# First attention of a four-layer graph network: the head sums move from GpSimd to VectorE

## The edit

- GpSimd does nothing in the first attention after the maximum. The remainder `VF - high` goes to VectorE, the middle part of the bf16 split to ScalarE; ScalarE's order of `high`, `middle` and `abc` changes.
- ScalarE copies only the first of the three parts out of PSUM; VectorE adds the second and third straight from PSUM (`head_sums`, `neighbours`), and weighs, normalises and adds in seven steps (`head_step`) that are placed one after each of the mask units 6 to 12 of the next half.
- ScalarE prepares 12 instead of 10 of the 16 comparisons of a half.
- The adjacency tiles pass six buffers instead of four.
- The masks' diagonals are restored during the last half and before its sums; the statistics of the first eight tiles are taken before the last head's sums.

```diff
-ADJ_OF = [0, 1, 2, 0, 1, 3, 2, 0, 1, 3, 2, 0, 3, 2, 3, 2]
+ADJ_OF = [0, 1, 2, 5, 3, 0, 1, 2, 5, 0, 3, 1, 2, 5, 4, 2]
...
-BY_SCALAR = [j for j in range(T) if j % 8 not in (0, 3, 6)]
+BY_SCALAR = [j for j in range(T) if j % 4 != 0]
...
-            for v in range(T // VG):
-                pool.wait_ge(*at("g0.mid", v + 1))
-                own = VF[:, v * VG:(v + 1) * VG]
-                nc.gpsimd.tensor_tensor(own, own, VH[:, v * VG:(v + 1) * VG, :, 0, :], ALU.subtract).then_inc(S("g0.rest"), 1)
...
-            def mask_sums(first, last):
-                for t in range(first, last):
-                    pool.wait_ge(*at("g0.mask_copied", t + 1))
-                    slot = t if t < TH else (t - 4) % TH
-                    src = T1.rearrange("p b t s w -> p (b t s w)")[:, slot * 396:(slot + 1) * 396].rearrange(
-                        "p (h s w) -> p h s w", h=HEADS, s=PARTS)
-                    dst = RM[:, t, :, :]
-                    link(nc.gpsimd.tensor_tensor(dst, src[:, :, 0, :], src[:, :, 1, :], ALU.add))
-                    nc.gpsimd.tensor_tensor(dst, dst, src[:, :, 2, :], ALU.add).then_inc(S("g0.rm"), 1)
-            def head_out(h, ib):
-                n = HEADS * ib + h
-                pool.wait_ge(*at("g0.copied", n + 1))
-                tiles = slice(ib * TH, (ib + 1) * TH)
-                pool_ops = [
-                    (RS, T1[:, n % 2, :, 0, :], T1[:, n % 2, :, 1, :], ALU.add),
-                    (RS, RS, T1[:, n % 2, :, 2, :], ALU.add),
-                    (RD, RM[:, tiles, h, :], RS[:, :, FH + 1:], ALU.subtract),
-                    (RD, RD, AU[:, tiles, 4 + h:5 + h].to_broadcast([P, TH, FH + 1]), ALU.mult),
-                    (RE, RS[:, :, 0:FH + 1], AU[:, tiles, h:h + 1].to_broadcast([P, TH, FH + 1]), ALU.mult),
-                ]
-                if n:
-                    pool.wait_ge(*at("g0.rec", n))
-                for o, a, b, op in pool_ops:
-                    link(nc.gpsimd.tensor_tensor(o, a, b, op))
-                link(nc.gpsimd.tensor_tensor(RE, RE, RD, ALU.add))
-                nc.gpsimd.nop().then_inc(S("g0.weighed"), 1)
-                pool.wait_ge(*at("g0.rec", n + 1))
-                link(nc.gpsimd.tensor_tensor(RE[:, :, 0:FH], RE[:, :, 0:FH], RDEN[:, 0:TH].rearrange("p (t a) -> p t a", a=1).to_broadcast([P, TH, FH]), ALU.mult))
-                xs = X[:, tiles, h * FH:(h + 1) * FH]
-                link(nc.gpsimd.tensor_tensor(xs, xs, RE[:, :, 0:FH], ALU.add))
-                nc.gpsimd.nop().then_inc(S("g0.x_added"), 1)
-            mask_sums(0, TH)
-            mask_sums(TH, TH + 4)
-            head_out(0, 0)
-            mask_sums(TH + 4, T)
-            for n in range(1, 2 * HEADS):
-                head_out(n % HEADS, n // HEADS)
...
+            def high(v):
                 act.wait_ge(*at("g0.vf", v + 1))
                 nc.scalar.copy(VH[:, v * VG:(v + 1) * VG, :, 0, :], VF[:, v * VG:(v + 1) * VG]).then_inc(S("g0.high"), 1)
-                abc(3 * v + 4, 3 * v + 7)
+            def middle(v):
+                act.wait_ge(*at("g0.rest", v + 1))
+                nc.scalar.copy(VH[:, v * VG:(v + 1) * VG, :, 1, :], VF[:, v * VG:(v + 1) * VG]).then_inc(S("g0.mid"), 1)
+            high(0)
+            abc(4, 6)
+            high(1)
+            middle(0)
+            abc(6, 8)
+            high(2)
+            middle(1)
+            abc(8, 11)
+            high(3)
+            middle(2)
+            abc(11, 14)
+            middle(3)
+            abc(14, 16)
...
-            def mask_sums(first, last, slot, bank):
-                for t in range(first, last):
-                    act.wait_ge(*at("g0.mask_ps", t + 1))
-                    at_ = (slot + t - first) * 396
-                    nc.scalar.copy(T1.rearrange("p b t s w -> p (b t s w)")[:, at_:at_ + 396], PS[:, bank + t - first, 0:396]).then_inc(S("g0.mask_copied"), 1)
-            def head_sums(n):
+            act.wait_ge(*at("mask", 11))
+            act.wait_ge(*at("g0.nb", 1))
+            act.wait_ge(*at("g0.abc", HEADS * NC))
+            def first_neighbours(r):
+                bank = (0, 4, 4, 0)[r]
+                act.wait_ge(*at("g0.mask_ps", 4 * (r + 1)))
+                part = PS[:, bank:bank + 4, 0:396].rearrange("p b (h s w) -> p b h s w", h=HEADS, s=PARTS)
+                nc.scalar.copy(RM[:, 4 * r:4 * r + 4], part[:, :, :, 0, :]).then_inc(S("g0.rm"), 1)
+            def first_sums(n):
+                bank = 4 * (n % 2)
                 act.wait_ge(*at("g0.m1_used", (n + 1) * T))
-                for b in range(4):
-                    last = nc.scalar.copy(T1[:, n % 2, 2 * b:2 * b + 2, :, :].rearrange("p t s w -> p (t s w)"), PS[:, 4 * (n % 2) + b, 0:396])
-                last.then_inc(S("g0.copied"), 1)
-            act.wait_ge(*at("mask0", T))
-            act.wait_ge(*at("g0.nb", 1))
+                part = PS[:, bank:bank + 4, 0:396].rearrange("p b (t s w) -> p b t s w", t=2, s=PARTS)
+                nc.scalar.copy(RS[:, n % 2].rearrange("p (b t) w -> p b t w", t=2), part[:, :, :, 0, :]).then_inc(S("g0.rs"), 1)
             reach(4)
-            mask_sums(0, TH, 0, 0)
-            reach(len(BY_SCALAR) + 6)
-            act.wait_ge(*at("g0.rm", TH))
-            head_sums(0)
-            mask_sums(TH, TH + 4, 4, 4)
-            reach(2 * len(BY_SCALAR) + 6)
-            act.wait_ge(*at("g0.rm", TH + 4))
-            head_sums(1)
-            act.wait_ge(*at("g0.weighed", 1))
-            mask_sums(TH + 4, T, 0, 0)
-            act.wait_ge(*at("g0.rm", T))
-            for n in range(2, 2 * HEADS):
-                if n + 1 < 2 * HEADS:
-                    reach((n + 2) * len(BY_SCALAR))
-                act.wait_ge(*at("g0.weighed", n - 1))
-                head_sums(n)
+            first_neighbours(0)
+            first_neighbours(1)
+            for n in range(1, 2 * HEADS):
+                reach(n * len(BY_SCALAR) + 4)
+                first_sums(n - 1)
+                if n < 3:
+                    first_neighbours(n + 1)
+            reach(2 * HEADS * len(BY_SCALAR))
+            first_sums(2 * HEADS - 1)
...
-                for t in range(T):
-                    last = V.bn_stats(STATS[:, t, :], X[:, t, :])
-                    last.then_inc(S(f"{ph}.stats"), 1)
+                for t in range(TH if ph == "f0" else 0, T):
+                    V.bn_stats(STATS[:, t, :], X[:, t, :]).then_inc(S(f"{ph}.stats"), 1)
...
-            def middle(v):
+            def rest(v):
                 own = slice(v * VG, (v + 1) * VG)
                 dve.wait_ge(*at("g0.vf", v + 1))
                 dve.wait_ge(*at("g0.high", v + 1))
-                V.tensor_tensor(VH[:, own, :, 1, :], VF[:, own], VH[:, own, :, 0, :], ALU.subtract).then_inc(S("g0.mid"), 1)
+                V.tensor_tensor(VF[:, own], VF[:, own], VH[:, own, :, 0, :], ALU.subtract).then_inc(S("g0.rest"), 1)
             def low(v):
                 own = slice(v * VG, (v + 1) * VG)
+                dve.wait_ge(*at("g0.rest", v + 1))
                 dve.wait_ge(*at("g0.mid", v + 1))
-                dve.wait_ge(*at("g0.rest", v + 1))
                 V.tensor_tensor(VH[:, own, :, 2, :], VF[:, own], VH[:, own, :, 1, :], ALU.subtract).then_inc(S("g0.vh"), 1)
             weigh(0)
             weigh(1)
-            middle(0)
+            rest(0)
+            masks(7)
             weigh(2)
-            masks(8)
-            middle(1)
+            rest(1)
             low(0)
             weigh(3)
-            middle(2)
+            masks(8)
+            rest(2)
             low(1)
             masks(10)
-            middle(3)
+            rest(3)
             low(2)
             masks(12)
             low(3)
             masks(T)
             dve.wait_ge(*at("g0.abc", HEADS * NC))
-            def recip(n):
-                dve.wait_ge(*at("g0.weighed", n + 1))
-                V.reciprocal(RDEN[:, 0:TH], RE[:, :, FH]).then_inc(S("g0.rec"), 1)
+            def neighbours(r):
+                bank = (0, 4, 4, 0)[r]
+                dve.wait_ge(*at("g0.rm", r + 1))
+                part = PS[:, bank:bank + 4, 0:396].rearrange("p b (h s w) -> p b h s w", h=HEADS, s=PARTS)
+                sums = RM[:, 4 * r:4 * r + 4]
+                link(V.tensor_tensor(sums, sums, part[:, :, :, 1, :], ALU.add))
+                V.tensor_tensor(sums, sums, part[:, :, :, 2, :], ALU.add).then_inc(S("g0.mask_copied"), 4)
+                if r in (1, 3):
+                    dve.wait_ge(*at("g0.mask_copied", 4 * (r + 1)))
+            done = [0]
+            def step(ins):
+                done[0] = mark(ins)
+            def then():
+                dve.wait_ge(*at("dve_chain", done[0]))
+            def head_sums(n):
+                dve.wait_ge(*at("g0.rs", n + 1))
+                bank = 4 * (n % 2)
+                part = PS[:, bank:bank + 4, 0:396].rearrange("p b (t s w) -> p b t s w", t=2, s=PARTS)
+                sums = RS[:, n % 2].rearrange("p (b t) w -> p b t w", t=2)
```

(76 more changed lines are left out.)

## The computation

```python
def _L0_gnn_ref(adj, input, weights, biases, phis):      # N = 2048, HEADS = 4, F_HEAD = 32
    x_prime = jnp.einsum('nd,hdf->hnf', input, weights) + biases[:, None, :]
    s_src = jnp.einsum('hnf,hf->hn', x_prime, phi_src)
    s_dst = jnp.einsum('hnf,hf->hn', x_prime, phi_dst)
    S = jax.nn.leaky_relu(s_src[:, :, None] + s_dst[:, None, :], negative_slope=0.2)
    mask = adj.astype(jnp.float32) + jnp.eye(N, dtype=jnp.float32) > 0
    attention = jax.nn.softmax(jnp.where(mask[None, :, :], S, -1e9), axis=-1)
    h = jnp.einsum('hij,hjf->hif', attention, x_prime)
    return jnp.transpose(h, (1, 0, 2)).reshape(N, HEADS * F_HEAD)
...
x = x + _L0_gnn_ref(adj, _layernorm(x, axis=-1), ...)
x = x + _L0_ffn_ref(_layernorm(x, axis=-1)[None], ...)[0]    # 16 experts by route, 2 layers
x = x + _L1_gnn_ref(...)
...
```

## Where the time went without the edit

| | |
|---|---|
| time, median of 3 | 1075.68 us (1073.33 to 1077.4) |
| the profiled execution | 1073.73 us, span 1072.0 us, mean TensorE clock 0.863 |
| busy over the span | TensorE 815.4 us (76%), VectorE 616.6 (58%), ScalarE 408.3 (38%), GpSimd 293.2 (27%) |
| mask sums on TensorE begin | 60.08 us |
| first half's products begin | 91.7 us |
| VectorE's last mask unit ends | 252.6 us |
| attention marked done, statistics of the next stage begin | 265.8 us |
| first expert tile on TensorE | 289.35 us |

### One profiled run, no edit

How to read it: one execution, slowest core, us unless ns; L and a number is a source line. 1 busy time by engine, 2 the same in 40 slices (tenths; PEclk the granted TensorE clock), 3 DMA queues, 4 the chain that set the end, 5 groups by cost and what they waited for, 6 DMA issues and landing times.

```text
span 1072.0 us, 16046 instructions
## 1 busy us (share of the span) xinstructions
PE 815.4 (76%) x4933; PEld 602.7 (56%) x4933; DVE 616.6 (58%) x1734; ACT 408.3 (38%) x738; POOL 293.2 (27%) x389
## 2 busy tenths in 40 slices
PE   3778877763699579849999749948988817994797
PEld 2335666653499534436777534537977714443575
DVE  5985678876587456452333452655544464755565
ACT  1416556652366256203334210104544305630232
POOL 2133454455343100010000010665777710001000
PEclk9989998877799779956999958967999957996699
DMA  7649993799994000000000002136998420000001
GB/s 248 234 177 322 350 355 110 217 336 344 357 356 159 16 1 0 1 20 1 21 20 20 4 1 89 35 107 184 285 285 228 132 79 1 0 1 11 3 18 50
DMA packets 88704, 138.69 MB, mean 129 GB/s; under 512 B 11985, under 2 KB 35647, under 8 KB 86592
## 3 DMA queue, kind: packets, MB, share of 16 engines
q1 hardware_dynamic: 84032, 133.44, 38.8%
q0 software_dynamic: 4096, 4.25, 1.2%
q10 hardware_dynamic: 512, 0.20, 0.1%
HBM read 64.87 MB, written 77.15 MB: 132 GB/s over the span
## 4 chain that ended last, share of the span: by engine, by line
PE 57%; DVE 17%; POOL 9%; issue 6%; DMA 6%; ACT 4%; SPq 1%; POOLq 0%; ACTq 0%; DVEq 0%
PE ps L811 11%; PE ps L985 8%; PE ps L994 8%; PE ps L759 5%; PE ps L714 3%; POOL arena L553 3%; PE ps L827 3%; DMA y_by_token<-arena,x_normed 3%; PE ps L662 2%; PE ps L930 2%; PE ps L700 2%; PE ps L938 2%; DVE arena L1399 2%; PE ps L801 2%; DVE ln_stats L1264 2%
## 5 line engine op out<-in xcount | busy, mean ns | idle before, releaser
L714 PE MATMUL ps<-arena 128*128 128x198 bf16 (+1 forms) x1024 | 110.0, 266 | 38.6 <-DVE arena L1401 22.6
L1736 DVE SCALAR_TENSOR_TENSOR x_residual<-ps,arena,x_residual 128x128 f32<-128x128 f32 x256 | 72.1, 344 | 103.9 <-PE ps L994 103.9
L714 PEld LDWEIGHTS ps<-arena 128*128 128x128 bf16 x1024 | 95.8, 105 | 54.2 <-issue 26.6
L811 PE MATMUL ps<-arena 128*128 128x512 f32 x256 | 114.5, 610 | 12.1 <-DVE arena L1510 12.1
L1074 ACT ACTIVATE x_normed<-arena 128x1024 bf16<-128x1024 f32 x80 | 89.3, 1151 | 82.9 <-DVE arena L1399 55.6
L994 PEld LDWEIGHTS ps<-arena 128*128 128x128 f32 x768 | 96.4, 193 | 30.3 <-issue 29.6
L1181 ACT ACTIVATE arena<-ps,arena 128x512 f32<-128x512 f32 x96 | 66.0, 688 | 113.6 <-PE ps L985 113.0
L614 POOL DMA_INDIRECT y_by_token<-arena,x_normed x96 | 94.4, 983 | 38.0 <-issue 22.3
L985 PE MATMUL ps<-x_normed_t,arena 128*128 128x512 f32 x192 | 96.6, 615 | 1.6 <-DVE x_residual L1721 1.6
L994 PE MATMUL ps<-arena 128*128 128x128 f32 x768 | 96.7, 276 | 0.0
L1510 DVE SCALAR_TENSOR_TENSOR arena<-arena,small,mask_t 128x2048 f32<-128x2048 f32 x32 | 75.1, 2351 | 35.6 <-PE ps L811 35.6
(11 more groups left out here) (290 smaller groups left out, 1368.1 us busy)
## 6 DMA issues: line engine op xcount, KB each, us to landing
x_by_expert<-blank_rows SPq DMA_DIRECT2D x32, 2064.0 KB, 23.5
arena<-in_f_w SPq DMA_DIRECT2D x96, 257.0 KB
mask_t<-in_adjt SPq DMA_DIRECT2D x7, 1024.0 KB, 5.9
arena<-x_by_expert SPq DMA_DIRECT2D x96, 64.5 KB
arena<-in_adjt SPq DMA_DIRECT2D x5, 1024.0 KB, 6.2
arena<-in_f_wr SPq DMA_DIRECT2D x1, 4112.0 KB, 18.9
x_normed<-in_adjt SPq DMA_DIRECT2D x4, 1024.0 KB, 4.8
arena<-in_f_wr SPq DMA_DIRECT2D x2, 1028.0 KB, 18.2
```

The source lines that it names most:

```text
L714: last = mm(PS[:, 4 * half + i // 2, (i % 2) * 198:(i % 2 + 1) * 198], M1[:, j % M1R, i * P:(i + 1) * P], VH[:, j, h, :, :] if isinstance( ...
L811: last = mm(PS[:, c, :], XV[:, j, :], QT[:, j % 2, c * CH:(c + 1) * CH], start=(j == 0), stop=(j == T - 1))
L1736: last = V.scalar_tensor_tensor(X[:, tt, :], PS[:, 4 + s % 2, t * P:(t + 1) * P], M["cmb"][:, tt, bass.ds(2 * q + b, 1)], X[:, tt, :], ALU ...
```

## Expected

VectorE was taken as the limit where the change acts, with a full DMA queue holding back part of the gain. Weights about 12 us earlier plus some 3 us of slack made 14 to 15 us: 1061.5 us, range 1054 to 1069.

## Measured

The edit saved 0.99% of the run time.

| | before | after |
|---|---|---|
| time, median of 19 | 1076.32 us (1069.27 to 1083.49) | 1065.98 us (1061.44 to 1073.63) |
| ratio | | 0.9901 (95% interval 0.9877 to 0.9925) |
| profiled execution | 1073.73 us, span 1072.0 us | 1061.58 us, span 1059.8 us |
| first half's products begin | 90.2 us | 89.6 us |
| third half done | 159.6 us | 157.2 us |

The account below looks back on a forecast made before the run.

Parts of the forecast that it names:

- A half of the attention: First attention, VectorE's work on one head for half the targets: about 15.9 us after the change, 3.2 us less.
- The end of the attention: First attention: it should end some 22 us earlier, near 243 us, with the tail behind the halves shrinking more.
- The start: Before the heads: no gain, TensorE's mask sums start 2 to 3 us later, which the shorter hand-over gives back.
- The weights behind the queue: Next stage's expert weights, passing a full DMA queue: they land about 12 us earlier, 8 of shift, 4 of gap.
- a gap in the train: Expert weight transfers: a gap of about 4 us before the last loads, counted as 4 us of gain.
- The slack behind the weights: Ahead of the first second-layer product of the experts: some 3 us gained on top of the earlier weights.
- The sum: Whole kernel: weights about 12 us earlier plus some 3 us of slack, 14 to 15 us gained.
- The way to slower: First attention: short steps between waiting units grow VectorE's half to 20 us or more, kernel 1080 us; chance of slower 0.03.

## Review

### Why the prediction was right in its direction and its range, and where its sum went wrong

**The main cause.** Two things make the outcome. GpSimd's elementwise operations held VectorE up, by slowing VectorE's own instructions as well as by letting it wait: with them gone a half of the attention (one head for half of the target nodes) shrank from 19.1 to 15.5 us and the attention ended at 242.3 us instead of 265.8. Less than half of that reached the end, because the next stage's expert weights come through one DMA queue behind stores of zeros for a later layer, and that queue was already full. This train of loads and stores starts when the fifth half is done and takes 93 us, in the kernel before (92.9 us) as in the changed one (93.5 us): the last weights landed at 281.8 us instead of 287.8. With the stores moved behind the weights, the changed kernel took 1046.06 us (4 executions) against 1065.98, while the same move left the old kernel where it was (1073.52 us, ratio 0.9988, interval 0.9948 to 1.0028).

**A half of the attention: right.** The forecast was 15.9 us, from terms that add up to 15.8: 12.0 us of mask units, 1.3 us for two sums and 2.5 us for seven steps. Measured: 15.5 us, with 0.7 us for each sum and about 0.35 us for a step. That VectorE took over work and its half became shorter all the same has three reasons. The old half held 13.2 us of mask units, 2.9 us of waiting for GpSimd, and some 3.0 us (19.1 − 13.2 − 2.9) by which VectorE's instructions were stretched while GpSimd worked. The last two are gone, ScalarE's two further comparisons take 1.2 us off the mask units, and the work taken over adds 3.5 us: 1.2 + 2.9 + 3.0 − 3.5 = 3.6 us. The shares of the wait and of the mask units are read from the traces and were not tested one by one. The stretching, the boldest part, was put to the test: with eight operations of the old sizes given back to GpSimd on scratch numbers, for which no engine had to wait, a half grew to 20.3 us and the kernel took 1074.75 us, as long as before the change (ratio 0.9999, interval 0.9969 to 1.0028).

The Trainium skill, page "SBUF — State Buffer", section "SBUF: two separate sides", says that a VectorE instruction with two inputs in SBUF and a GpSimd instruction that reads SBUF compete for a shared pair of ports, and that whichever starts first holds it for its whole instruction. This case's trace agrees as far as it goes: a VectorE operation with two SBUF inputs that takes 0.42 us alone took 1.53 us while GpSimd worked. No run here separates the ports from another reason for the slowing.

**The end of the attention: right.** Forecast near 243 us, measured 242.3. From the last mask unit to the mark it was 13.2 us before and 6.9 us now, since the last two heads' work no longer passed GpSimd one after the other and the diagonals were restored in the last half.

**The start: right in its outcome.** The forecast was no gain before the heads, with TensorE's mask sums 2 to 3 us later and a shorter hand-over that gives it back. The mask sums began 3.6 us later (63.7 instead of 60.1 us), and TensorE's wait behind them fell from 4.25 to 1.53 us. The first half's products began at 89.6 us instead of 90.2, and those of the second source tile at 93.0 us in both kernels.

**The weights behind the queue: the mechanism right, the size wrong.** The step said that the weights would land 12 us earlier: 8 us because the fifth half is done earlier, which lets the train of loads go, and 4 us from a gap in the train that would close. It was 6.0 us. The fifth half was done 6.7 us earlier; the 8 us stood there without a working, and of the 6.7 us 2.4 had been gained by the end of the third half (157.2 instead of 159.6 us) and 4.3 came in the two halves behind it. The gap of 4 us did not exist: in the old kernel the DMA engines were full between 256 and 266 us (share 1.06), still at 0.96 from 266 to 270 us where the last loads start, and the train took 92.9 us before and 93.5 after. I had worked the gap out from sizes and a mean rate, where the busy share of that stretch could have been read. The Trainium skill, page "DMA: Bandwidth & Descriptors", section "Queues, rings and completion order", says that each DMA engine consumes descriptors in ring order. The trace agrees: behind the stores of zeros a load of 128 KB that could have gone at 242.3 us was issued at 248.5 us and took 14.7 us to land, and the group of loads that it belongs to landed at 267.7 us. With the stores moved away it went at 242.7 us and took 1.9 us.

**The slack behind the weights: near.** Forecast 3 us; the stage ended 8.1 us earlier with weights 6.0 us earlier, so 2.1 us.

**The sum.** 14 to 15 us forecast, 8.1 us at the end of the next stage in the traces, 10.3 us by the medians. So the forecast gain was too large by about 4 to 6 us, and that is the 12 us of the weights, which were 6.0 us. The rest of the program is the same code, yet in the two profiled executions it differed by another 4 us. The second attention took 96.7 us (mean granted clock of TensorE 0.87) instead of 101.1 (0.84), the stage behind it 150.4 us (0.90) instead of 153.1 (0.87), and the fourth attention 100.0 us (0.86) instead of 96.8 (0.87). Whether the change has a part in this or only the single execution is open: the 19 executions of either kernel spread over 12 to 14 us, so the 2.2 us between 8.1 and 10.3 us can't be given a place. I predicted 1061.5 us in a range of 1054 to 1069, and the kernel took 1065.98; the mechanism held in both halves of the argument, and the range was wide enough for the term that was too large.

**The way to slower did not come.** It had VectorE's half growing to 20 us because of the short steps between the units. The steps brought no idle time. A half of 20 us is possible all the same, but it is made by GpSimd: it was 20.3 us with GpSimd's work given back on scratch numbers.

### What to carry to other kernels

Moving elementwise work from GpSimd to a VectorE that is already the limit can shorten it: count a part of GpSimd's busy time beside VectorE's operations (about half of it here) as a cost of VectorE's, and test it with the same work on scratch that nobody waits for. When a stage is made shorter, look at what its successor fetches and what stands ahead of that in the queue; stores with no near deadline belong behind loads that have one. A gap in a queue should be read from its busy share, not computed from sizes.

### What the runs showed that I had not expected

- GpSimd's work on scratch numbers cost more than expected: 4.8 us of each half, where 2 to 3 us had been read from the old kernel. The traces give most of the reason. In both kernels GpSimd works 9.1 to 9.2 us a half. In the old one some 2.6 us of it ran while VectorE stood waiting for it, so about 6.5 us ran beside VectorE and stretched it by 3.0 us; in the test all 9.1 us ran beside it and stretched it by 4.8 us. That is 0.46 and 0.53 us for each microsecond of GpSimd's work.
- The old kernel sat exactly where two limits met: its weights landed 22.0 us after the end of the attention with the queue full and 21.6 us after it with the queue free. A test of the queue on the old kernel alone would have shown nothing to gain, and it was worth 19.9 us by the medians after the change.
- The second attention took 96.7 us in the changed kernel's trace (mean granted TensorE clock 0.87) and 99.8 to 101.4 us in the traces of the four other kernels (0.84 to 0.86), and the fourth attention 100.0 us there and 96.8 to 97.0 us in the others. With one trace of each kernel, stages that the change does not touch can differ by 3 to 4 us, for a change of 10.
